# Swapping the two halves of the exp buffer in an attention loop

**Profile.** How to read it: one execution, slowest core, us unless ns; L and a number is a source line. 1 busy time by engine, 2 the same in 40 slices (tenths; PEclk the granted TensorE clock), 3 DMA queues, 4 the chain that set the end, 5 groups by cost and what they waited for, 6 DMA issues and landing times.

```text
span 3081.4 us, 30970 instructions; the slowest of 8 cores (3072.8 to 3081.4 us)
## 1 busy us (share of the span) xinstructions
PE 2585.4 (84%) x12053; PEld 1195.8 (39%) x12262; DVE 772.0 (25%) x1140; ACT 591.6 (19%) x761; POOL 172.3 (6%) x323
## 2 busy tenths in 40 slices
PE   4778787778787878789579898999999899898993
PEld 3334343435252535334134343444434344343441
DVE  0222222221313121321642213122131312212126
ACT  0332424242333333332000000000000000000031
POOL 1000000000000000000000101010010101001000
PEclk9899989889898998899689999999999999999996
DMA  9210101010101010014224344343434434344423
GB/s 154 40 28 14 28 14 28 14 28 15 28 14 28 14 17 15 11 22 68 41 42 79 60 78 69 66 74 64 80 62 76 68 69 72 59 77 67 69 45 119
DMA packets 50720, 155.26 MB, mean 50 GB/s; under 512 B 6162, under 2 KB 6290, under 8 KB 49298
## 3 DMA queue, kind: packets, MB, share of 16 engines
q0 software_dynamic: 47264, 142.69, 27.6%
q1 hardware_dynamic: 3314, 10.59, 0.9%
HBM read 287.54 MB, written 8.39 MB: 96 GB/s over the span
## 4 chain that ended last, share of the span: by engine, by line
PE 74%; DMA 9%; DVE 9%; issue 5%; ACT 4%; DVEq 0%; ACTq 0%; POOL 0%; POOLq 0%
PE pb L775 14%; PE pb L792 14%; PE pb L849 9%; DMA wslab<-w_t 6%; PE pb L318 6%; PE pb L401 6%; PE pb L395 5%; PE pb L447 4%; PE pb L454 4%; PE pb L538 4%; PE pb L468 3%; DMA R_bf<-x_t 2%; DVE scr_f L341 1%; DVE scr_f L345 1%; ACT scr_bf L475 1%
## 5 line engine op out<-in xcount | busy, mean ns | idle before, releaser
L849 PE MATMUL pb<-aog,wslab 128*128 128x512 bf16 x2006 | 457.6, 381 | 63.8 <-DMA wslab<-w_t 61.2
L775 PE MATMUL pb<-xy,wslab 128*128 128x512 bf16 x2004 | 463.4, 387 | 3.4 <-issue 1.3
L792 PE MATMUL pb<-xy,wslab 128*128 128x512 bf16 x2011 | 450.5, 379 | 1.9
L786 ACT ACTIVATE scr_bf<-pb 128x512 bf16<-128x512 f32 x128 | 69.5, 595 | 1328.4 <-PE pb L775 1328.4
L849 PEld LDWEIGHTS pb<-aog,wslab 128*128 128x128 bf16 x2048 | 195.5, 98 | 322.5 <-issue 102.4
L475 ACT ACTIVATE scr_bf<-pb,mq_sb 128x1024 bf16<-128x1024 f32 x256 | 283.3, 1113 | 178.9 <-PE pb L468 178.9
L775 PEld LDWEIGHTS pb<-xy,wslab 128*128 128x128 bf16 x2048 | 203.3, 100 | 253.1 <-issue 21.7
L401 PE MATMUL pb<-R_bf,wslab 128*128 128x512 bf16 x768 | 293.4, 382 | 5.9 <-ACT vbuf L306 3.9
L792 PEld LDWEIGHTS pb<-xy,wslab 128*128 128x128 bf16 x2048 | 200.4, 98 | 241.6
L395 PE MATMUL pb<-R_bf,wslab 128*128 128x512 bf16 x728 | 278.4, 382 | 0.0
L862 DVE TENSOR_TENSOR R_f<-pb,R_f 128x512 f32<-128x512 f32 x256 | 177.1, 692 | 346.7 <-PE pb L849 333.4
(11 more groups left out here) (111 smaller groups left out, 1484.5 us busy)
## 6 DMA issues: line engine op xcount, KB each, us to landing
wslab<-w_t POOLq DMA_DIRECT2D x128, 512.0 KB, 5.0
wslab<-w_t POOLq DMA_DIRECT2D x128, 256.0 KB, 3.7
wslab<-wv_t POOLq DMA_DIRECT2D x8, 1024.0 KB, 8.5
R_bf<-x_t POOLq DMA_DIRECT2D x16, 512.0 KB, 7.3
wslab<-wq_t POOLq DMA_DIRECT2D x8, 1024.0 KB, 8.2
wslab<-wk_t POOLq DMA_DIRECT2D x8, 1024.0 KB, 7.9
wslab<-wo_t POOLq DMA_DIRECT2D x16, 512.0 KB, 6.1
y<-R_f SPq DMA_DIRECT2D x16, 512.0 KB, 2.7
```

The source lines that it names most:

```text
L775: last = t.matmul(pa[nc2].ap(), wslab.ap()[:, W1OFF[s1] + dc * 128: W1OFF[s1] + dc * 128 + 128], xy.ap()[:, dc * TL + nc2 * 512: dc * TL + ...
L792: last = t.matmul(pa[4 + nc2].ap(), wslab.ap()[:, W3OFF[s1] + dc * 128: W3OFF[s1] + dc * 128 + 128], xy.ap()[:, dc * TL + nc2 * 512: dc * ...
L849: last = t.matmul(pa[wb + nc2].ap(), wslab.ap()[:, W2OFF[s2] + fc * 128: W2OFF[s2] + fc * 128 + 128], aog.ap()[:, fc * TL + nc2 * 512: fc ...
```

**Timings so far.**

| what | value |
|---|---|
| median of 3 runs | 3121.46 us (3082.11 to 3479.02) |
| the profiled execution's own time | 3083.01 us |
| its span on the slowest core | 3081.4 us |
| spans of the 8 cores | 3072.8 to 3081.4 us |
| mean granted TensorE clock of the cores | 0.929 to 0.933 |
| busy, share of the span: PE, DVE, ACT, POOL | 84%, 25%, 19%, 6% |

**Reference program.**

```python
q = proj(Wq, bq); k = proj(Wk, bk); v = proj(Wv, bv)
q = _apply_rotary(q, cos, sin)
k = _apply_rotary(k, cos, sin)
attn = jnp.einsum('bhqd,bhkd->bhqk', q, k) * scale
attn = jax.nn.softmax(attn, axis=-1)
out = jnp.einsum('bhqk,bhkd->bhqd', attn, v)
...
x = _layernorm(x + attention(x))
x = _layernorm(x + ffn(x))      # 8 experts of width 1024, the best 2 weighted
```

**Patch.** The exp of chunk `kc` writes, and the four matmuls behind it read, half `1 - j` of `scr_bf` instead of half `j` (`j = kc % 2`). The PSUM buffers keep their order, and the number and the shapes of the instructions stay as they are.

```diff
                 def sums_pvs(kc):
                     j = kc % 2
+                    so = (1 - j) * 1024
                     for qb in range(2):
...
                             pa[6 + qb].ap(), ones_sq.ap(),
-                            scr_bf.ap()[:, j * 1024 + qb * 512:
-                                        j * 1024 + qb * 512 + 512],
+                            scr_bf.ap()[:, so + qb * 512: so + qb * 512 + 512],
...
-                            r=[f"sb{2 * j + qb}", "ones"], w=[f"pa{6 + qb}"])
+                            r=[f"sb{2 * (1 - j) + qb}", "ones"], w=[f"pa{6 + qb}"])
...
-                            r=[f"sb{2 * j + qb}", f"vb{kc}"], w=[f"pa{4 + qb}"])
+                            r=[f"sb{2 * (1 - j) + qb}", f"vb{kc}"],
+                            w=[f"pa{4 + qb}"])
...
-                    A(lambda s, j=j: s.activation(
-                        scr_bf.ap()[:, j * 1024:(j + 1) * 1024],
+                    so = (1 - j) * 1024
+                    A(lambda s, j=j, so=so: s.activation(
+                        scr_bf.ap()[:, so:so + 1024],
                         pb[j].ap(), AF.Exp, bias=mq_sb.ap()[:, 6:7],
                         scale=SCALE),
                         r=[f"pa{2 * j}", f"pa{2 * j + 1}", "mq"],
-                        w=[f"sb{2 * j}", f"sb{2 * j + 1}"])
+                        w=[f"sb{2 * (1 - j)}", f"sb{2 * (1 - j) + 1}"])
```

More of the change, by code:

```diff
@@ L445, in sums_pvs @@
                     j = kc % 2
+                    so = (1 - j) * 1024
                     for qb in range(2):
-                        T(lambda t, kc=kc, j=j, qb=qb: t.matmul(
+                        T(lambda t, kc=kc, so=so, j=j, qb=qb: t.matmul(
                             pa[6 + qb].ap(), ones_sq.ap(),
-                            scr_bf.ap()[:, j * 1024 + qb * 512:
-                                        j * 1024 + qb * 512 + 512],
+                            scr_bf.ap()[:, so + qb * 512: so + qb * 512 + 512],
                             start=(kc == 0), stop=(kc == NDC - 1),
                             skip_group_check=True),
-                            r=[f"sb{2 * j + qb}", "ones"], w=[f"pa{6 + qb}"])
-                        T(lambda t, kc=kc, j=j, qb=qb, hl=hl: t.matmul(
+                            r=[f"sb{2 * (1 - j) + qb}", "ones"], w=[f"pa{6 + qb}"])
+                        T(lambda t, kc=kc, so=so, j=j, qb=qb, hl=hl: t.matmul(
                             pa[4 + qb].ap(),
```

**Outcome.** Faster: a run takes 1.2% less time than it did.

The changed kernel takes 0.9876 of the time of the kernel before (95% interval 0.9862 to 0.9890): faster by 1.2%, about 38 us of the 3083 us. Its median is 3046.22 us over 8 runs, and its profiled execution took 3044.28 us, with a span of 3042.7 us on the slowest core. Runs in which the granted clock of a whole die fell are left out of all ratios.

A forecast was written before the change was run, and what follows sets the result against it. Each attention loop's head was taken as bound by a chain of waits, not TensorE's work. Starting the sums 1.49 us earlier in 16 heads gives 24 us, from 3083 to 3059 us, range 3038 to 3083 us.

The forecast's parts named there:

- The first exp starts about 0.1 us after its score pair: Head of each attention loop: the first exp starts at 124.18 us instead of 125.78 us, 1.60 us earlier.
- the sums start 1.49 us earlier: Behind the second score pair, which still waits for L341: sums start near 125.55 us instead of 127.04 us.
- The second exp, which now needs the half that L345 reads, gets no new wait: Second exp of each head: its scores end at 125.71 us, after L345 ends at 125.68 us, so no new wait.
- The gain is the earlier start alone, 1.49 us a head: All attention loops: only the sums' earlier start counts, 1.49 us a head, 24 us over 16 heads.
- the clock might rise earlier because the idle time (the hole) is gone: TensorE clock in the attention loops: an earlier rise makes the gain perhaps 36 us (3047 us).
- The strongest way to no gain: Each head: the clock rises about 3 us later, costing 1.5 us each at half rate and giving 3083 us.

**Why the prediction was right, and where its sum was too small.**

The main cause: in each of 16 heads the first exp waited for a RoPE multiply (L345) that still read the half of the buffer the exp was to overwrite. TensorE stood idle 1.32 us for it, and, coming out of a longer wait at 1.2 GHz, it stayed at 1.2 GHz for 8.43 us of the loop (mean of all heads and cores). The swap removes the wait: the idle time is gone, the stretch at 1.2 GHz lasts 4.17 us, and a loop is 2.68 us shorter. With the swap kept and that one wait put back, the time was that of the kernel before (ratio 0.9996, 0.9983 to 1.0010); with the old halves and only the first exp sent to a buffer of its own, the attention loops summed to 408.7 us, as in the changed kernel (407.8 us) and not as before (450.7 us).

- Forecast: faster by about 24 us, to 3059 us, in a range of 3038 to 3083 us. The direction and the range were right (3046.22 us, ratio 0.9876, a gain of about 38 us).
- The first exp starts about 0.1 us after its score pair, and the sums start 1.49 us earlier: right. Counted from the first score matmul, the exp starts at 1.21 us and the sums at 2.49 us instead of 4.02 us, 1.53 us earlier.
- The second exp, which now needs the half that L345 reads, gets no new wait: right, by a thin margin. It starts 0.15 us after its scores end, and L345 is done 0.02 us before they end.
- The gain is the earlier start alone, 1.49 us a head: here the step failed. It is the right size of the earlier start, but the loops became 2.68 us a head shorter (42.9 us over 16). The sum gave the clock nothing and left it to the range. The forecast did say that the clock might rise earlier because the idle time (the hole) is gone, and that the gain would then be perhaps 36 us (3047 us). That is what happened, and it belonged into the likeliest case. That the time came so near to 3047 us is in part luck: the loops gained more than 36 us, and the slowest core, which sets the time, gained 38.7 us where the mean of the cores gained 42.1 us.
- The clock's term, measured: with the wait left in and three useless matmuls put into the hole, the loops became 25.7 us shorter (1.61 us a head), and their time at 1.2 GHz fell from 135.0 to 77.6 us. The step from there to the changed kernel is another 17.2 us (1.08 us a head). So, counted in this order, the clock is the larger part. The two overlap, because the 1.53 us by which the sums move forward are in part spent at half rate. An estimate from the means: TensorE does the sums and what follows at the low level from 2.49 to 4.17 us in the changed kernel, and from 4.02 to 4.85 us with the hole filled. That is 0.85 us more, which costs 0.43 us, and 1.53 - 0.43 = 1.10 us is near the 1.08 us found. The same estimate for the first step, half of 8.43 - 4.85 us, gives 1.79 us where 1.61 us was measured; what takes the rest was not tried.
- The strongest way to no gain was that the clock would rise about 3 us later in each head: it did not. Its low stretch, from the first score matmul, lasts 4.17 us against 8.43 us before.

The Trainium skill, on the page "TensorE: Matmul & The Clock Gate" (section "What's actually happening"), says that the slow level is the default and that activity releases it. The filled hole agrees: with added activity alone the clock rose earlier (after 4.85 us, not 8.43 us) in a loop whose needed work was as late as before. The same page (section "Wait — 56ns, not 53.3ns?") gives 426.7 ns from start to start for matmuls of 512 columns at the low level and 215.7 ns at the high one; in the first loop of the kernel before, matmuls start 0.42 to 0.43 us apart at the low level and 0.21 to 0.22 us apart at the high one.

**What to carry to other kernels.**

When a ring of two buffers is handed from one stage to the next, see which half the earlier stage reads last, and let the first write of the next stage go to the other one: a choice of parity, at no cost, was worth 1.2% here. And where a short idle time of TensorE falls in a slow-clock stretch, ask whether it costs more than its length (here 1.32 us of idle time cost 2.68 us): read in the timeline where the pace doubles, and put the moved rise into the sum as a term of its own. A run with useless matmuls in the idle time tells the clock's part from the wait's.

**What was not expected.**

An idle time of 1.32 us in each loop kept TensorE at 1.2 GHz 3.6 us longer (8.43 us against 4.85 us with useless matmuls in it, the wait left as it was). Useless work on the busiest engine made this kernel 0.7% faster. With that work the stretches between the loops had 19 us more at the low level and took 7.7 us longer, so that a part of the gain went back there; why stays open. The changed kernel does not show the same: its 2.7 us and 2.3 us more are not clear of the 2.8 us and 1.3 us of the kernel with the wait put back, which gained nothing.
